# Second attention: batch 0's query stack from TensorE, and the order of the first three groups

### What does this kernel compute?

```python
x = x + _L0_xattn_ref(_layernorm(x), ctx_1024, ...)     # windowed attention
x = x + _L0_ffn_ref(_layernorm(x), ...)                 # routed experts
x = x + _L1_xattn_ref(_layernorm(x), ctx_1024, ctx_1024, ...)
x = x + _L1_ffn_ref(_layernorm(x), ...)                 # convolution between two layers

def _L1_xattn_ref(query, key, value, Wq, bq, Wk, bk, Wv, bv, Wo, bo):
    ...
    q = proj(query, Wq, bq)
    k = proj(key, Wk, bk)
    v = proj(value, Wv, bv)
    scores = jnp.einsum('bhqd,bhkd->bhqk', q, k) / jnp.sqrt(jnp.float32(D_K))
    attn = jax.nn.softmax(scores, axis=-1)
    ctx = jnp.einsum('bhqk,bhkd->bhqd', attn, v)
    ctx = ctx.transpose(0, 2, 1, 3).reshape(B, Sq, D_MODEL)
    return ctx @ Wo.T + bo
```

### What was edited?

Batch 0's query stack is no longer built by splitting and by transfers. VectorE lays out, for each head, the eight query weights four times side by side (`head_wq`), and the biases and masks beside them. TensorE writes the biases into four banks at step 0 and adds the 16 heads' products at step 2; ScalarE copies each bank's 32 rows into `qs` as float16, and VectorE subtracts that from the bank for the rows of the low terms. The transfers bring the first group's other three batches.

Group 1's keys are projected at step 1 and not 3, its rows turned at step 6 and not 4, its queries projected at step 7 and not 5. Group 2's rows are combined and normalised on VectorE and not on GpSimd. Three more gathers are issued ahead of step 0. ScalarE clears the third key buffer in place of VectorE, and clears `vs` later. The first group's low keys are made right after its combine.

```diff
+    SECOND_K, SECOND_APPLY, SECOND_X, SECOND_Q = 1, 6, 6, 7
...
             conv = ConvTail(nc, m, a, p, k, sem, st, out, room)
+            low_mask = sb("low_mask", [P, 1])
+            head_mask = prob[1][:, 4, 0:H]
+            bias_cols = prob[1][:, 5, 0:UP].rearrange("p (t d) -> p t d", d=DH)
+            head_wq = prob[1][:, 0:4, :].rearrange("p h s -> p (h s)").rearrange("p (h t d) -> p h t d", t=TERMS, d=DH)
...
-        def group_at(step, after):
+        def group_at(step, after, second=None):
...
                 return FIRST
+            if layer == 1 and step == second:
+                return FIRST + 1
...
             g = (at + LEAD) // GB
+            if layer == 1 and second is not None and g == 1:
+                return None
...
             return m.c_t[:, GT * (g - NG * layer):GT * (g - NG * layer) + GT]
...
+        def own_queries(u):
+            return qs[FIRST % SLOTS][0:UP, 4 * u:4 * u + 4, 0:S]
...
                                      ).then_inc(k_in[i], 16)
-                g = group_at(step, Q_PROJ + 1)
+                g = group_at(step, Q_PROJ + 1, SECOND_Q + 1)
...
                     sp.wait_ge(q_lo, g + 1)
-                    for part, landed in ((slice(0, S), q_first), (slice(S, GT), q_in[i])) if g == FIRST else ((slice(0, GT), q_in[i]),):
+                    parts = ((slice(0, GT), q_in[i]),)
+                    if g == FIRST:
+                        parts = ((slice(0, S), q_first), (slice(S, GT), q_in[i]))[layer:]
+                    for part, landed in parts:
...
                 last.then_inc(weighed, 1)
-                pl.wait_ge(weighed, g - 1)
+                pl.wait_ge(weighed, g - 2)
...
                     norm_root(nc, m, pl, norm, g)
-                    if g > FIRST + 1:
+                    if g > FIRST + 1 + layer:
...
                 if layer == 1 and step == 0:
-                    for b in range(GB, 2 * GB):
-                        gather(b)
+                    gather(2 * GB - 1)
...
                 g = group_at(step, -1)
-                if layer == 1 and g is not None and g > FIRST + 1:
+                if layer == 1 and g is not None and g > FIRST + 2:
...
+                g = group_at(step, QUERY + 1)
...
                     act.dma_start(dst[:, :], src).then_inc(p.first_in, 16)
-            if layer == 1:
-                for i in range(2):
-                    last = copy(vs[i][:, :, :, :].rearrange("p b h w -> p (b h w)").rearrange("p (a s) -> p a s", s=S),
-                                m.id32[:, :].unsqueeze(1).to_broadcast([P, GB * VN * VM // S, S]), scale=0.0)
-                last.then_inc(ones_made, 1)
...
                 exp(km, 1)
-                g = group_at(step, X_TURN + 1)
+                g = group_at(step, X_TURN + 1, SECOND_X + 1)
...
+                    for i in range(2):
+                        last = copy(vs[i][:, :, :, :].rearrange("p b h w -> p (b h w)").rearrange("p (a s) -> p a s", s=S),
+                                    m.id32[:, :].unsqueeze(1).to_broadcast([P, GB * VN * VM // S, S]), scale=0.0)
+                    last.then_inc(ones_made, 1)
+                if layer == 1 and step == QUERY - 2:
+                    copy(ks[1][:, :, :].rearrange("p h (b s) -> p (h b) s", b=GB),
+                         m.plain_k[:, :].unsqueeze(1).to_broadcast([P, H * GB, S])).then_inc(cleared[1], 1)
                 exp(km, 3)
-                g = group_at(step, Q_PROJ + 1)
+                g = group_at(step, Q_PROJ + 1, SECOND_Q + 1)
...
                     split(g, 0, q_hi, q_in)
+                if layer == 1 and step == Q_PROJ + 1:
+                    for u in range(4):
+                        act.wait_ge(q_heads, u + 1)
+                        copy(own_queries(u), own_bank[u][0:UP, :].rearrange("p (h s) -> p h s", h=4)).then_inc(q_high, 1)
...
+            def take_stats(g):
+                if layer == 1:
+                    if g <= FIRST + 2:
+                        combine(g - NG)
+                    if g == FIRST:
+                        lower(FIRST, 1, k_hi, k_lo)
+                    dve.wait_ge(combined, g - NG + 1)
+                elif g == 1:
+                    dve.wait_ge(p.x_second, 16)
+                elif g >= 2:
+                    dve.wait_ge(m.x_in[g % 2], 16 * (g // 2))
+                norm_stats(nc, dve, norm, g, rows(g))
...
                     lower(FIRST, 0, q_hi, q_lo)
+                if layer == 1 and step == Q_PROJ + 1:
+                    for u in range(4):
+                        dve.wait_ge(q_high, u + 1)
+                        v.scalar_tensor_tensor(own_queries(u), own_queries(u), low_mask[0:UP, 0:1],
+                                               own_bank[u][0:UP, :].rearrange("p (h s) -> p h s", h=4), ALU.mult, ALU.add).then_inc(q_made, 1)
+                if layer == 1 and step == 0:
+                    for i in range(2):
+                        dve.wait_ge(m.y_stored[i], 16 * (NQ // 2))
+                    v.tensor_reduce(head_mask[:, :], m.id32[:, :].rearrange("p (d h) -> p h d", h=H), AX.X, ALU.add)
+                    v.tensor_reduce(low_mask[:, :], m.id32[:, UP // 2:UP], AX.X, ALU.add, negate=True)
+                    for term in range(TERMS):
+                        v.tensor_copy(head_wq[:, :, term, :], m.wq[1][:, :].rearrange("p (d h) -> p h d", h=H))
+                        last = v.tensor_reduce(bias_cols[:, term, :], m.id32[:, :].rearrange("p (d h) -> p d h", h=H), AX.X, ALU.add)
+                    last.then_inc(masks_made, 1)
+                    dve.wait_ge(masks_made, 1)
+                    v.tensor_scalar(bias_cols[:, :, :], bias_cols[:, :, :], m.qkb[:, 0:1], None, ALU.mult).then_inc(masks_made, 1)
...
                 g = group_at(step, STATS)
-                if g is not None:
-                    if layer == 1:
-                        if g <= FIRST + 1:
-                            combine(g - NG)
-                        dve.wait_ge(combined, g - NG + 1)
-                    elif g == 1:
-                        dve.wait_ge(p.x_second, 16)
-                    elif g >= 2:
-                        dve.wait_ge(m.x_in[g % 2], 16 * (g // 2))
-                    norm_stats(nc, dve, norm, g, rows(g))
+                if g is not None and not (layer == 1 and g == FIRST + 2):
+                    take_stats(g)
...
                 g = group_at(step, K_PROJ + 1)
-                if g is not None:
+                if g is not None and not (layer == 1 and g == FIRST):
                     lower(g, 1, k_hi, k_lo)
-                g = group_at(step, 1)
-                if g is not None and g <= FIRST + 1:
+                g = group_at(step, 1, SECOND_APPLY)
+                if g is not None and g <= FIRST + 1 + layer:
...
                     clear_values()
-                if layer == 1 and step == 1:
+                if layer == 1 and step == QUERY:
                     mark_ones()
-                if layer == 1 and step == 4:
-                    clear(1)
-                g = group_at(step, Q_PROJ + 1)
+                g = group_at(step, Q_PROJ + 1, SECOND_Q + 1)
...
                     lower(g, 0, q_hi, q_lo)
+                g = group_at(step, STATS)
+                if g is not None and layer == 1 and g == FIRST + 2:
+                    take_stats(g)
...
                     pe.wait_ge(k_in[slot(t)], 16 * TERMS * (t // GB // SLOTS + 1))
-                if u == 0 and t == base:
-                    pe.wait_ge(q_first, 16 * TERMS * (layer + 1))
+                if u == 0 and t == base and layer == 0:
+                    pe.wait_ge(q_first, 16 * TERMS)
+                if u == 0 and t == base and layer == 1:
+                    pe.wait_ge(q_made, 4)
...
                     last.then_inc(turned_c, 1)
-                g = group_at(step, K_PROJ)
+                g = group_at(step, K_PROJ, SECOND_K)
...
                     mm.matmul(o_proj, o_t[out % 2][:, :], m.wo[layer][:, :], start=True, stop=True).then_inc(out_proj, 1)
-                g = group_at(step, X_TURN)
+                if layer == 1 and step == 0:
+                    pe.wait_ge(masks_made, 2)
+                    for u in range(4):
+                        mm.matmul(own_bank[u][0:UP, :], bias_cols[:, :, :].rearrange("p t d -> p (t d)"),
+                                  head_mask[:, 4 * u:4 * u + 4].unsqueeze(2).to_broadcast([P, 4, S]), start=True, stop=False)
+                g = group_at(step, X_TURN, SECOND_X)
...
                     last.then_inc(turned_x, 1)
-                g = group_at(step, Q_PROJ)
+                g = group_at(step, Q_PROJ, SECOND_Q)
...
                     mm.matmul(x_bank[:, :], m.wq[layer][:, :], x_t[:, :], start=True, stop=True).then_inc(q_proj, 1)
+                if layer == 1 and step == Q_PROJ:
+                    for u in range(4):
+                        for j in range(4):
+                            h = 4 * u + j
+                            last = mm.matmul(own_bank[u][0:UP, S * j:S * j + S],
```

(18 more changed lines are left out.)

### Where does the old version spend its time?

The page is one execution under the profiler, slowest core; times in us unless marked ns, Lnnn a source line. Parts: engine busy times, 40 slices in busy tenths (PEclk is TensorE's granted clock), DMA queues, the critical chain, the costliest instruction groups (busy, mean ns, idle before and its releaser), DMA issues.

```text
span 658.1 us, 15746 instructions
## 1 busy us (share of the span) xinstructions
PE 541.5 (82%) x5531; PEld 345.8 (53%) x5531; DVE 441.7 (67%) x1287; ACT 402.2 (61%) x857; POOL 325.5 (49%) x407
## 2 busy tenths in 40 slices
PE   4689889999987789767424699999998799999995
PEld 1345455555546645455212477777776555444443
DVE  5665797667743884399536578776779566676753
ACT  2146566667778546588541176766676457777776
POOL 7122220999964674199466776665310213433321
PEclk9679899999995589799655699999999799999998
DMA  2589532535000122322336536544440000000101
GB/s 73 93 136 180 66 43 43 63 50 80 10 2 1 40 86 61 103 59 57 83 61 88 77 60 70 72 67 59 55 51 3 1 2 1 17 17 17 28 22 33
DMA packets 50637, 35.06 MB, mean 53 GB/s; under 512 B 7680, under 2 KB 48896, under 8 KB 50560
## 3 DMA queue, kind: packets, MB, share of 16 engines
q1 hardware_dynamic: 45888, 29.44, 27.1%
q0 software_dynamic: 2048, 4.20, 2.7%
q10 hardware_dynamic: 2624, 0.41, 0.5%
HBM read 13.32 MB, written 7.34 MB: 31 GB/s over the span
## 4 chain that ended last, share of the span: by engine, by line
PE 34%; DVE 13%; issue 7%; DMA 6%; ACT 4%; POOL 4%; DVEq 1%; POOLq 0%; ACTq 0%
PE bank L1197 11%; DVE a_nmax L661 3%; DMA a_back<-y_sorted,pos 3%; PE bank L842 3%; DMA qs<-a_nmax_t 3%; PE bank L868 3%; PE bank L825 3%; PE bank L1724 2%; PE bank L1744 2%; DVE e_th L1540 2%; DVE e_z L1573 1%; PE bank L1207 1%; PE bank L1797 1%; PE bank L1222 1%; PE bank L941 1%
## 5 line engine op out<-in xcount | busy, mean ns | idle before, releaser
L661 DVE TENSOR_REDUCE a_nmax<-bank 128x4 f32<-128x384 f32 (+1 forms) x256 | 151.5, 616 | 67.9 <-PE bank L822 37.7
L550 ACT ACTIVATE a_prob<-bank 128x512 f32<-128x512 f32 x256 | 148.0, 599 | 69.3 <-PE bank L842 38.7
L1197 PE MATMUL bank<-qs 128*128 128x512 f32 x192 | 89.5, 602 | 5.1 <-ACT qs L1174 5.1
L868 PE MATMUL bank<-a_prob,a_vs 128*32 128x128 f32 (+1 forms) x1536 | 70.2, 316 | 0.5 <-ACT a_o_t L550 0.5
L825 PE MATMUL bank<-a_ks,qs 127*128 127x128 f16 x512 | 47.9, 229 | 17.1 <-DVE a_nmax L661 17.0
L313 POOL TENSOR_TENSOR a_wide<-a_mv,eps 128x4 f32<-128x4 f32 x16 | 3.2, 200 | 117.2 <-DVE a_mv L305 117.2
L1197 PEld LDWEIGHTS bank<-qs 128*128 128x128 f32 x192 | 34.0, 190 | 37.5 <-issue 30.6
L868 PEld LDWEIGHTS bank<-a_prob,a_vs 128*32 128x32 f32 x1536 | 40.5, 111 | 23.4 <-issue 14.3
L1037 POOL TENSOR_SCALAR a_ks<-a_ks 128x512 f32<-128x512 f32 x32 | 19.6, 613 | 62.1 <-ACT a_ks L1151 61.5
L825 PEld LDWEIGHTS bank<-a_ks,qs 127*128 127x128 f16 x512 | 33.4, 101 | 28.2 <-DVE a_nmax L661 26.1
L822 PE MATMUL bank<-a_ks,qs 127*64 127x96 f16 x1024 | 39.3, 220 | 7.8 <-DVE a_nmax L661 5.6
(11 more groups left out here) (240 smaller groups left out, 1270.4 us busy)
## 6 DMA issues: line engine op xcount, KB each, us to landing
qs<-a_hi SPq DMA_DIRECT2D x28, 128.0 KB
qs<-a_lo SPq DMA_DIRECT2D x28, 128.0 KB
e_h_in<-h_sorted SPq DMA_DIRECT2D x40, 64.0 KB, 1.9
y_sorted<-e_y SPq DMA_DIRECT2D x10, 256.0 KB, 2.3
x_res<-in_x SPq DMA_DIRECT2D x8, 256.0 KB, 9.3
a_ctx_tok<-in_ctx SPq DMA_DIRECT2D x8, 256.0 KB, 9.0
a_ks<-a_hi SPq DMA_DIRECT2D x16, 128.0 KB
a_ks<-a_lo SPq DMA_DIRECT2D x16, 128.0 KB
```

The source lines that it names most:

```text
L550: return f.activation(out, in_, func, **more)
L661: v.tensor_reduce(nmax[t % 2][:, 4 * u:4 * u + 4], src, AX.X, ALU.max, negate=True).then_inc(maxed, 1)
L868: last = mm.matmul(weighted_out[VM * u:VM * u + VM, S * i:S * i + WIDE], values[:, pv % GB, h if layer == 1 else c, :], probs[:, h:h + WID ...
L1197: mm.matmul(tile, self.xp[g % 2][:, t % GB, tap:tap + S], self.taps[:, tap, :], start=tap == 0, stop=False)
```

### How fast was the old version?

| what | before |
|---|---|
| median of 3 runs | 662.42 us (661.12 to 665.66) |
| time of the profiled execution | 659.86 us |
| span of its profile | 658.1 us |
| mean granted TensorE clock, share of full speed | 0.897 |
| TensorE matmul busy | 541.5 us (82%) |
| VectorE busy | 441.7 us (67%) |
| ScalarE busy | 402.2 us (61%) |
| GpSimd busy | 325.5 us (49%) |

### What was expected?

In the second attention's head no engine is full and the order of work sets the time. Turning group 2 some 4.7 us earlier takes 662.4 to 657.7 us; predicted 657.5, range 651.5 to 662.5.

### Did it help?

The edit cost 1.4% of the run time.

The changed kernel takes 672.95 us, the median of 4 runs (669.24 to 673.79), where the kernel before took 663.31 us in the same comparison: a ratio of 1.0145, with a 95% interval from 1.0109 to 1.0181. It is slower by about 9.6 us.

The account below looks back on a forecast made before the run.

Parts of the forecast that it names:

- the rest of the attention follows this start: Second attention after its head: group 2's turning some 4.7 us earlier carries to the end, 662.4 to 657.7 us.
- Group 2 can thus be turned some 4.7 us earlier: Head of second attention: VectorE replacing GpSimd saves about 2.7 us in weighing and adding, 2 us in normalising, against 370.2.
- Batch 0's scores: Head of second attention: these start at 348 to 352 us instead of 356.81, a gain of 5 to 9 us there.
- Group 2's last gather: Head of second attention: still behind GpSimd's root of group 1, so issued near 352 us again, landing near 360.
- The added products: TensorE, batch 0's queries: two sets of 2,048 columns, about 8 us each at most; first in gather wait, second in path.
- The strongest way to the other side: Before batch 0's scores: added products, evictions and ScalarE's clearing delay queues and group 2's gather; near 665 us; slower 0.08.

### Why was the prediction wrong?

**The main cause.** The kernel became slower, 672.95 us against 663.31, because the change put the query projection of group 1 (batches 4 to 7) behind batch 1's scores, so that the stack of these queries was not in place when batch 4 needed it. TensorE waited 10.28 us there, the two stretches behind the wait took 2.2 us more than before, the first and part of the second at a granted clock of 0.50 in place of 1.00, and nothing later gave that back. With group 1's normalising, turning and query projection put back to their old steps and all the rest of the change kept, the kernel took 662.89 us, 0.999 of the kernel before. With the new steps kept, but group 1's queries made and sent first within their step, the wait was 1.01 us and the kernel took 660.6 us, 0.9946 of before.

**The step that failed: "the rest of the attention follows this start".** The prediction followed the first batches from their scores to group 2's turning and then carried the gain to the end. It counted what group 1's move gives batch 0, and said nothing of when group 1's own queries are read: it never set a deadline for them. In the kernel before:

```profile
360.85 1.26 SPq L475 DMA_DIRECT2D qs<-a_hi  x2
...
370.28 1.11 PE L930 MATMUL bank<-id,a_xn 128*128 128x128 f32 x4 [1.32 <-POOL a_xn L322]
...
376.64 0.61 PE L825 MATMUL bank<-a_ks,qs 127*128 127x128 f16 x8
```

Their transfers (the first row) went out at 360.85 us for batch 4's scores at 376.64 us (the last), 15.8 us ahead. After, they went out at 369.76 us, and TensorE was ready for batch 4 at 375.51 us, 5.8 us later. That is not enough: in two runs with no keys ahead in the queue, the queries were used 11.6 us after their first issue (370.54 to 382.14 us, and 364.56 to 376.13 us), in both after a wait; behind group 2's keys it took 16.0 us (369.76 to 385.79 us). By the same 11.6 us I estimate the spare time before at some 4 us. The change moved the issue by 8.9 us and put four key transfers ahead.

**Why the queries were so late.** The projection ended at 362.33 us, yet the low part began at 369.00 us. On ScalarE the split of group 2's keys stood ahead, which waited 2.25 us for a key transfer until 364.03 us, so that both splits were done at 365.30 us. On VectorE the low part of group 2's keys, batch 2's maxima and group 2's normalising still stood ahead. With the queries' transfers put ahead of the keys' and nothing else, the kernel took 666.95 us and TensorE waited 5.79 us, so about 4.5 us of the wait was the queue's order and 4.8 us, down to the 1.01 us, the engines' order.

**"Group 2 can thus be turned some 4.7 us earlier": mis-sized.** The sum rests on this term: the adding and the normalising of group 2's rows, moved from GpSimd to VectorE, were to save 2.7 and 2 us. Group 2 was turned at 369.88 us against 370.28, 0.4 us earlier. VectorE finished the rows at 368.47 us, 1.75 us before GpSimd's 370.22, because both pieces waited for their turn in it: the adding began at 361.26 us, straight after batch 1's maxima. The normalising took 2.42 us where four rows had taken 1.12. The rest went in TensorE's wait, 4.34 us up to 369.88 us, for the low part of group 1's queries, whose bank the turning needs. With group 1's queries first in their step, the turning came at 368.72 us.

**What held.** Batch 0's scores were estimated at 348 to 352 us and came at 349.55. Group 2's last gather was put near 352 us and was issued at 353.41. The added products took 5.34 and 5.67 us where 8 us had been set as the most for each. The strongest way to the other side named added work that holds up single queues and a later gather of group 2; neither was it. The added work without the move cost nothing that can be measured: 662.89 us, against 664.17 us for the kernel before beside it. VectorE's share was not the cause either: with group 2's rows back on GpSimd and the late place kept, the kernel took 675.81 us and TensorE waited 13.62 us.

**What stays open.** With group 1's queries first in their step, the gain is 3.6 us (0.0054 of the 664.17 us beside it), where the forecast amounted to 4.9 (662.42 less 657.5). Which part of it comes from TensorE's stack and which from VectorE's rows wasn't tried apart under that order. Nor do the traces show the whole gain. Counted from the attention's first matmul, batch 4's maxima are turned 1.9 us sooner than before (59.05 us against 60.91) and batch 15's only 0.5 us sooner; that profiled execution, at 663.32 us, is the slowest of its ten, while the one of the kernel before, at 659.86 us, is faster than all of its timed runs.

One more loss stays unexplained. Near batch 16 TensorE stands still for 1.79 us in the changed kernel, and for 1.79 to 2.14 us in each of the four others that have most of the change, with no releaser that the profile names; the kernel before has no such wait. With group 1's old place it ends at 446.45 us, and from batch 15's turning of the maxima to batch 17's that kernel takes 11.08 us where the kernel before takes 10.06. So the change may cost about 1 us there.

### What carries over to other kernels?

When work is moved back to let something else start earlier, write down for every moved result who reads it next and when, and the whole way there: the making, the places in each engine's order, the queue, the flight. Here the first reader came four batches later, and the spare time was some 4 us by estimate where the move took 8.9. And if a move costs more than it brings, look at the order within the step before undoing it: three places in line, on ScalarE, on VectorE and in the transfer queue, made the difference between 1.0145 and 0.9946.

### What did the runs show of the hardware?

**Transfers ahead in a queue delayed those behind.** The four query transfers of 128 KB each took 11.6 us from first issue to use when they went first, 16.0 us behind four key transfers of 128 KB that began 3.5 us earlier in the same queue, and 17.7 us behind four that began 2.6 us earlier (with group 2's rows on GpSimd). Four gathers ran beside them each time. The Trainium skill, "DMA: Bandwidth & Descriptors", section "Two DMAs through the same engine are not ordered", says that descriptors of one queue of a transfer engine start in order, while an earlier one's writing need not be done when a later one is. The three times agree with the start in order.

**Behind a long wait TensorE worked at the lower clock level.** In the 10.28 us wait the granted clock was 1.00 until 380 us and 0.50 (1.2 GHz) from 382 us, and it was 0.50 still from 385.79 to 389.81 us, when matmuls ran again. That stretch, from batch 4's scores to the next turning, took 4.02 us; behind the wait of 5.79 us it took 4.02 us too, at 0.50. Behind the wait of 1.01 us it took 2.84 us, at a clock of 1.00, and in the kernel before, with no wait, 2.86 us, at 1.00.

**Beside a GpSimd add VectorE's normalising took longer, by about the add's length.** Group 2's normalising on VectorE took 2.42 us in the changed kernel; its rows take 0.34 us each as a rule, but one took 1.65 us. GpSimd began a 1.27 us add of the bias in the same stretch:

```profile
366.34 1.27 POOL L555 TENSOR_TENSOR x_res<-x_res,bo 128x512 f32<-128x512 f32 x1
```

```profile
L322 DVE TENSOR_SCALAR a_xn<-x_res,a_mv,a_rs x12: 332/340/1650, 337.9 to 368.1; 128x128 f32<-128x128 f32 x12
```

(The second fence is the view of one line, with its count and its shortest, median and longest time in ns.) With group 1's old place it was the same, 2.43 us beside the same add; with group 1's queries first, where the add had started 0.37 us earlier than the normalising, it was 1.77 us. The Trainium skill, "SBUF — State Buffer", section "SBUF: two separate sides", calls the port pair that VectorE and GpSimd share an exclusive lock, held for a whole instruction by whichever starts first; VectorE takes part in it only with some kinds of operation, and no run shows that this normalising is one. The lengths agree: 1.12 plus 1.27 is 2.39 us. No run here took the add away, so the lock itself wasn't isolated.
